# Layer 1's keys for two batches at once, in split parts, with the work laid out over pairs of batches

**Profile.** The page is one execution under the profiler, slowest core; times in us unless marked ns, Lnnn a source line. Parts: engine busy times, 40 slices in busy tenths (PEclk is TensorE's granted clock), DMA queues, the critical chain, the costliest instruction groups (busy, mean ns, idle before and its releaser), DMA issues.

```text
span 1211.4 us, 26800 instructions
## 1 busy us (share of the span) xinstructions
PE 1174.9 (97%) x9280; PEld 1054.2 (87%) x9280; DVE 828.6 (68%) x1618; ACT 913.4 (75%) x3309; POOL 500.9 (41%) x554
## 2 busy tenths in 40 slices
PE   1899999999999999999999999999999999999998
PEld 1788898998898999898999998999988899989886
DVE  4776677766677766677766677766676766776753
ACT  4587777787777787777877777877777877777775
POOL 2444443444443444443443443543533443534422
PEclk7999999999999999999999999999999999999999
DMA  8223311222312223311232212233202223212200
GB/s 283 90 87 95 96 53 60 79 96 96 95 48 67 78 96 96 94 46 62 86 96 96 90 40 69 90 96 96 89 29 75 95 96 95 74 40 79 70 9 18
DMA packets 56059, 98.24 MB, mean 81 GB/s; under 512 B 12652, under 2 KB 43116, under 8 KB 55928
## 3 DMA queue, kind: packets, MB, share of 16 engines
q0 software_dynamic: 9216, 50.34, 12.9%
q1 hardware_dynamic: 46168, 45.69, 11.8%
q10 hardware_dynamic: 544, 0.52, 0.1%
HBM read 80.25 MB, written 16.28 MB: 80 GB/s over the span
## 4 chain that ended last, share of the span: by engine, by line
PE 95%; DVE 2%; DMA 1%; issue 1%; ACT 1%; POOL 0%; POOLq 0%; ACTq 0%
PE turn_ps L878 27%; PE turn_ps L1018 15%; PE score_ps L878 14%; PE c_ps L1002 11%; PE pT_ps L989 9%; PE g_ps L944 9%; PE g_ps L878 7%; PE turn_ps L906 2%; DMA near<-kv_table,row_now 1%; DVE prod L626 0%; DMA kv_table<-kv 0%; ACT probs L485 0%; DVE s L632 0%; POOL near L336 0%; DVE w0kv_lo L745 0%
## 5 line engine op out<-in xcount | busy, mean ns | idle before, releaser
L350 POOL TENSOR_TENSOR probs<-probs,rsum 128x480 f32<-128x480 f32 x256 | 294.3, 1154 | 582.9 <-DVE rsum L721 581.0
L485 ACT ACTIVATE probs<-score_ps,neg_max 128x120 f32<-128x120 f32 x1024 | 355.7, 370 | 3.5 <-DVE neg_max L717 2.6
L495 ACT ACTIVATE pT_sb<-pT_ps 120x512 f32<-120x512 f32 x256 | 154.3, 603 | 103.6 <-PE pT_ps L989 103.6
L485 ACT ACTIVATION_READ_ACCUMULATOR probs<-score_ps,neg_max 128x1 f32 x1024 | 222.4, 217 | 0.0
L717 DVE TENSOR_REDUCE neg_max<-score_ps 128x4 f32<-128x480 f32 x256 | 164.6, 643 | 11.8 <-PE score_ps L878 10.8
L989 PE MATMUL pT_ps<-ident,probs 128*120 128x128 f32 x1024 | 155.3, 274 | 2.1 <-ACT pT_sb L495 1.1
L878 PE MATMUL turn_ps<-x1T_hi,w1q_hi 128*128 128x256 f32 x512 | 152.9, 299 | 0.1
L1018 PE MATMUL turn_ps<-w1o_hi,c_hi 128*128 128x256 f32 x512 | 149.2, 291 | 0.0
L878 PE MATMUL score_ps<-k_hi,q_hi 128*128 128x240 f32 x512 | 143.5, 280 | 1.7 <-ACT probs L485 1.0
L878 PE MATMUL turn_ps<-x1T_hi,w1q_lo 128*128 128x256 f32 x512 | 144.5, 282 | 0.0
L878 PE MATMUL turn_ps<-x1T_lo,w1q_hi 128*128 128x256 f32 x512 | 144.2, 282 | 0.0
(11 more groups left out here) (103 smaller groups left out, 2934.1 us busy)
## 6 DMA issues: line engine op xcount, KB each, us to landing
xT_in<-in_xT SPq DMA_DIRECT2D x32, 256.0 KB, 4.3
x_in<-in_x SPq DMA_DIRECT2D x32, 256.0 KB, 4.4
out<-y SPq DMA_DIRECT2D x32, 256.0 KB, 2.2
kv_table<-kv SPq DMA_DIRECT2D x32, 240.0 KB, 2.4
ctxT_in<-in_ctxT SPq DMA_DIRECT2D x32, 120.0 KB, 4.5
ctx_in<-in_ctx SPq DMA_DIRECT2D x32, 120.0 KB, 5.0
v_sb<-in_w1v SPq DMA_DIRECT2D x1, 1024.0 KB, 5.3
near<-in_w1q SPq DMA_DIRECT2D x1, 1024.0 KB, 8.2
```

Source lines behind the costliest of these rows:

```text
L350: pool.tensor_tensor(p, p, rsum[:, g % 4, :].unsqueeze(2).broadcast_to([P, HG, CTX]), ALU.mult).then_inc(norm_done, 1)
L485: last = act.activation(probs[g % 4][:, h, :], score_ps[g % 2][:, h * CTX:(h + 1) * CTX], ACT.Exp, bias=neg_max[:, g % 4, h:h + 1], accum_ ...
L495: act.activation(pT_sb[0:CTX, hg % 2, :, t * P:(t + 1) * P], pT_ps[0:CTX, :].rearrange("p (h n) -> p h n", h=HG), ACT.Copy).then_inc(pT_do ...
```

**Starting point.**

| what | value |
|---|---|
| device time, median of 3 (lowest to highest) | 1213.41 us (1213.28 to 1214.75) |
| profiled execution: its own time / its span | 1213.25 us / 1211.4 us |
| TensorE matmul busy, whole span | 1174.9 us (97%), 9280 instructions |
| TensorE matmul busy, 300 to 1100 us | 800.00 of 800.00 us, 6356 instructions, granted clock 1.00 |
| ScalarE / VectorE / GpSimd busy | 913.4 / 828.6 / 500.9 us (75 / 68 / 41%) |
| the chain that ended last, by engine | PE 95%, DVE 2%, DMA 1%, issue 1%, ACT 1% |
| keys (`g_ps` from `ctxT_in`, `w1k_sb`) in that chain | 9% |
| first of 40 slices (30.3 us), TensorE busy | 1 tenth; clock granted 0.7 |

**Reference program.**

```python
def layer0(x, ctx, idx, gamma_q, gamma_kv, Wq, Wk, Wv, Wo):        # H = 16, hd = 16
    q = split(rmsnorm(x, gamma_q) @ Wq.T)
    kn = rmsnorm(ctx, gamma_kv)
    k, v = split(kn @ Wk.T), split(kn @ Wv.T)
    mask = abs(ctx_pos - idx[:, :, None]) <= 1
    w = where(mask, square(relu(q @ k.T / sqrt(hd))), 0)
    out = (w / maximum(w.sum(-1), 1e-6)) @ v
    return x + out @ Wo.T

def layer1(h, ctx, wq, wk, wv, wo, norm_w):                        # H = 16, hd = 64
    q = split_heads(rmsnorm(h, norm_w) @ wq)
    k, v = split_heads(ctx @ wk), split_heads(ctx @ wv)            # 256 -> 1024
    return h + merge(softmax(q @ k.T) @ v) @ wo
```

**Change tried.**

- Keys are now made in the same three fp32r products as the rest. `w1k` is split into `w1k_hi` and `w1k_lo`, and the split contexts of an even and an odd batch lie side by side in `cT_hi`/`cT_lo`, so that one matmul streams 2 x 120 columns. `k_hi` and `k_lo` hold two batches.
- `xT_in`, `ctxT_in`, `near` and `prod` go from two buffers to one, and `y` goes: the result is written over `x1`, and `residual0` of a batch waits for the store of the batch two before.
- The four shared PSUM banks are one set that `TURNS` hands out, over two batches. The order of pieces on every engine is written anew for a pair of batches (slot j does batches 2j and 2j+1).
- At the start, `w1q`, `w1k`, `w1v` and `w1o` come in that order through two staging places: each is loaded when the one before it in its place has been split. The splitting of `w1v` moves from VectorE to GpSimd.

```diff
-        w1k_sb = sb("w1k_sb", [P, DC, E1])
+        w1k_hi, w1k_lo = sb("w1k_hi", [P, DC, E1], F32R), sb("w1k_lo", [P, DC, E1], F32R)
-        xT_in = [sb(f"xT_in{u}", [P, DC, T]) for u in range(2)]
+        xT_in = sb("xT_in", [P, DC, T])
-        ctxT_in = [sb(f"ctxT_in{u}", [P, DC, CTX]) for u in range(2)]
+        ctxT_in = sb("ctxT_in", [P, DC, CTX])
-        cT_hi = [sb(f"cT_hi{u}", [P, DC, CTX], F32R) for u in range(2)]
+        cT_hi = sb("cT_hi", [P, DC, 2, CTX], F32R)
-        near = [sb(f"near{u}", [P, TT, NEIGH, 2, D]) for u in range(2)]
+        near = sb("near", [P, TT, NEIGH, 2, D])
-        k_hi, k_lo = sb("k_hi", [P, EC, 2 * CTX], F32R), sb("k_lo", [P, EC, 2 * CTX], F32R)
+        k_hi, k_lo = sb("k_hi", [P, 2, EC, 2 * CTX], F32R), sb("k_lo", [P, 2, EC, 2 * CTX], F32R)
...
-            load_weight(w1v_stage, w1v, w1v_in)
+            load_weight(w1q_stage, w1q, w1q_in)
             store_kv(0, 0)
             load_weight(small_stage[3], w0oT, small_in[3])
-            load_weight(w1q_stage, w1q, w1q_in)
+            sp.wait_ge(w1q_done, 1)
+            load_weight(w1k_stage, w1k, w1k_in)
+            wait(sp, cT_done, 1, 0, 1)
+            wait(sp, xT_done, 1, 0, 1)
             load(1, 1)
-            load_weight(w1k_sb[:, :, :], w1k, w1k_in)
             sp.wait_ge(small_split, 4)
+            load_weight(w1v_stage, w1v, w1v_in)
+            sp.wait_ge(w1v_done, 1)
             load_weight(w1o_stage, w1o, w1o_in)
...
             def next_inputs(c, u):
                 wait(sp, x1_done, 1, c, 1)
                 wait(sp, rs_done, 1, c, 1)
-                wait(sp, xT_done, 1, c, 1)
-                wait(sp, cT_done, 1, c, 1)
-                wait(sp, pe_k, 2, c, 2)
+                wait(sp, xT_done, 1, c + 1, 1)
+                wait(sp, cT_done, 1, c + 1, 1)
                 load(c + 2, u)
...
             def rows_ready(c, u):
                 wait_kv_out(pool, c, u)
                 wait(pool, row_copied, 1, c, 1)
-                wait(pool, vprod_done, 2, c - 2, 2)
+                wait(pool, vprod_done, 2, c - 1, 2)
...
             def residual0(c, u):
                 wait(dve, pe_oW, 1, c, 1)
-                wait(dve, y_done, 2, c - 2, 2)
+                wait(dve, y_out, 16, c - 2, 16)
...
-            def keys(c, u, k):
-                bank = g_ps[:, k * 512:(k + 1) * 512]
-                for n in range(4):
-                    cols = slice((4 * k + n) * P, (4 * k + n + 1) * P)
-                    for ch in range(DC):
-                        last = pe.matmul(bank[:, n * CTX:(n + 1) * CTX], w1k_sb[:, ch, cols], ctxT_in[u][:, ch, :],
-                                         start=ch == 0, stop=ch == DC - 1)
+            def keys(m, q):
+                bank = take_bank(f"K{q}", 2 * m)
+                wait(pe, cT_done, 1, 2 * m + 1, 1)
+                for n in range(2):
+                    cols = slice((2 * q + n) * P, (2 * q + n + 1) * P)
+                    last = split_product(bank[:, n * 2 * CTX:(n + 1) * 2 * CTX],
+                                         [((w1k_hi[:, ch, cols], w1k_lo[:, ch, cols]),
+                                           (cT_hi[:, ch, :, :].rearrange("p a n -> p (a n)"),
+                                            cT_lo[:, ch, :, :].rearrange("p a n -> p (a n)"))) for ch in range(DC)])
                 last.then_inc(pe_k, 1)
...
             def out_high(c):
...
                 if first(c):
                     w1o_high()
...
+            def w1q_high():
                 act.wait_ge(w1q_in, 16)
                 for ch in range(DC):
                     last = act.activation(w1q_hi[:, ch, :], w1q_stage[:, ch, :], ACT.Copy, scale=gamma[:, 2, ch:ch + 1])
                 last.then_inc(w1q_hi_done, 1)
+
+            def more_weights():
+
+                small_high(3, w0o_hi[:, :, :])
+                act.wait_ge(w1k_in, 16)
+                act.activation(w1k_hi[:, :, :], w1k_stage, ACT.Copy).then_inc(w1k_hi_done, 1)
+                act.wait_ge(w1v_in, 16)
+                act.activation(w1v_hi[:, :, :], w1v_stage, ACT.Copy).then_inc(w1v_hi_done, 1)
...
+            def w1v_low():
+
+                pool.wait_ge(w1v_hi_done, 1)
+                pool.tensor_tensor(w1v_lo[:, :, :], w1v_stage, w1v_hi[:, :, :].bitcast(F32), ALU.subtract).then_inc(w1v_done, 1)
```

More of the change, by code:

```diff
@@ L31, with earlier_tenants @@
 EPS0, EPS1, EPS_DEN = 1.1920929e-07, 1e-06, 1e-06
[L34 to L49, removed]
+FIRST_PAIR, LAST_PAIR = -2, NB // 2 + 1
+TURNS = [("q_3", -1, 0), ("oT", 0, 1), ("oW", 0, 1), ("q0", 1, 2), ("v_0", 0, 1), ("v_1", 0, 0), ("xT", 0, 1),
[4 rows of a table added]
+BANK = {(name, c % 2): bank for name, c, bank in TURNS}
+def earlier_tenants():
+    earlier, last = {}, {}
+    for j in range(FIRST_PAIR, LAST_PAIR + 1):
+        for name, c, bank in TURNS:
+            if 0 <= 2 * j + c < NB:
+                earlier[name, 2 * j + c] = last.get(bank)
+                last[bank] = (name, 2 * j + c)
+    return earlier
+EARLIER = earlier_tenants()
 def first(batch):
@@ L269, in next_inputs, with slot @@
                 wait(sp, rs_done, 1, c, 1)
-                wait(sp, xT_done, 1, c, 1)
-                wait(sp, cT_done, 1, c, 1)
-                wait(sp, pe_k, 2, c, 2)
+                wait(sp, xT_done, 1, c + 1, 1)
+                wait(sp, cT_done, 1, c + 1, 1)
                 load(c + 2, u)
[L275 to L283, removed]
+            def slot(j):
+                live = lambda c: 0 <= 2 * j + c < NB
+                more = lambda c: 0 <= 2 * j + c < NB - 2
+                later = lambda c: 1 <= 2 * j + c < NB
+                if live(0):
+                    store(2 * j, 0)
+                if more(2):
+                    next_inputs(2 * j + 2, 0)
+                if later(4):
+                    store_kv(2 * j + 4, 0)
+                if live(1):
+                    store(2 * j + 1, 1)
+                if more(3):
+                    next_inputs(2 * j + 3, 1)
+                if later(5):
+                    store_kv(2 * j + 5, 1)
             slots(sp, slot)
@@ L360, in _ @@
             split_xT(0, 0)
-            def slot(s, u, kind):
-                live = lambda stage: 0 <= kind - stage < NB
-                later = lambda stage: 1 <= kind - stage < NB
-                if live(0):
[L366 to L372, removed]
-                if later(0):
[L374 to L392, removed]
+            pool.memset(k_hi[:, 1, :, :].bitcast(F32), 0.0)
@@ new lines, in slot @@
+            def slot(j):
+                live = lambda c: 0 <= 2 * j + c < NB
+                later = lambda c: 1 <= 2 * j + c < NB
+                if live(-2):
+                    pT_copy(2 * j - 2, 7)
+                if live(-1):
+                    exponentials(2 * j - 1, 1)
+                if live(0):
+                    k_high(j, 0)
+                if live(-2):
+                    c_high(2 * j - 2, 3)
+                if live(-1):
+                    exponentials(2 * j - 1, 2)
+                    exponentials(2 * j - 1, 3)
+                    pT_copy(2 * j - 1, 0)
+                if live(0):
+                    k_high(j, 1)
+                if live(-1):
+                    pT_copy(2 * j - 1, 1)
+                    exponentials(2 * j - 1, 4)
+                    q_high(2 * j - 1, 3)
+                if live(0):
+                    out_high(2 * j)
+                if live(-1):
+                    pT_copy(2 * j - 1, 2)
+                    exponentials(2 * j - 1, 5)
+                    pT_copy(2 * j - 1, 3)
+                if live(0):
+                    squares1(2 * j, 0)
+                if live(1):
+                    layer0_q(2 * j + 1, 1)
+                if live(0):
+                    v_copy(2 * j, 0, 0)
+                    normed1(2 * j, 0)
+                    x1T_high(2 * j)
+                    v_copy(2 * j, 0, 1)
+                if live(-1):
+                    c_high(2 * j - 1, 0)
+                    exponentials(2 * j - 1, 6)
+                if live(0):
+                    k_high(j, 2)
+                if live(-1):
+                    pT_copy(2 * j - 1, 4)
+                if live(0):
+                    q_high(2 * j, 0)
+                if live(-1):
+                    exponentials(2 * j - 1, 7)
+                if live(0):
+                    q_high(2 * j, 1)
+                if live(-1):
+                    c_high(2 * j - 1, 1)
+                if later(2):
+                    squares(2 * j + 2, 0)
+                if live(0):
+                    exponentials(2 * j, 0)
+                if live(-1):
+                    pT_copy(2 * j - 1, 5)
+                if live(0):
+                    exponentials(2 * j, 1)
+                    q_high(2 * j, 2)
+                if live(-1):
+                    pT_copy(2 * j - 1, 6)
+                if live(0):
+                    k_high(j, 3)
+                if live(-1):
+                    c_high(2 * j - 1, 2)
+                    pT_copy(2 * j - 1, 7)
```

(198 more changed lines are left out.)

582 lines of the change are left out of this document (290 added, 292 removed), and 4 rows, old and new, of the table TURNS.

**After the run.** New time over old: 1.0107, so slower.

The changed kernel takes 1226.99 us (median of four, 1223.68 to 1231.06) against 1213.35 us before: 1.0107 times as long, 95% interval 1.0091 to 1.0124. It is slower, where a gain of 21 us was forecast. The profiled execution has a span of 1225.0 us, 13.6 us more than before.

The account below looks back on a forecast made before the run. TensorE was taken to bound the kernel, busy for all of 800 us between 300 and 1100 us. From 1213.4 us, less 28 for cheaper keys, plus 7 for the start, came about 1192 us, range 1183 to 1211 us.

Parts of the forecast that it names:

- The price of the keys: TensorE's key products: 48 fp32r matmuls a pair take about 5.4 us instead of 7.12 us, saving about 28 us over 16 pairs.
- in the steady stage I expect little new idle time: TensorE, steady stage: little new idle time, since the neighbours' gather still starts several pieces ahead of its use.
- The rival: Single-buffered context load starts late, VectorE stands at the next split; TensorE loses 2 us a pair, about 1218 us; slower 0.12.
- The start: Large weights load one behind the other, `w1o` waiting for `w1v`'s split on GpSimd; 5 to 8 us more of start.

**Why the prediction of a gain was wrong.**

The main cause: the keys gave back what was forecast, but two things that the change added took more. In the steady stage the input load now starts late and beside a gather, because its single buffer is freed late: with the piece that frees it moved ahead, and nothing else changed, the kernel took 18.1 us less. At the start the large weights pass one behind the other through two staging places, and the start took 11.8 us more; without the loads and splits of two of these weights it took no longer than before.

- **The price of the keys was right.** The forecast took six matmuls of the same shape, 0.67 us, from the scores. The new block of 12 measures 1.34 us, so 5.4 us a pair of batches against 7.1 us for plain fp32: 1.7 us a pair, about 28 us in the kernel. TensorE bound the steady stage before (800 of 800 us busy), so this was a gain wherever TensorE could keep busy.

- **The step that failed: "in the steady stage I expect little new idle time".** A pair of batches took 73.28 us after and 73.02 us before, so all of the 1.7 us and 0.3 us more were lost: 2.0 us a pair. TensorE idled 18.0 us between 300 and 1100 us, where it had idled none. The forecast argued from the gather of the neighbours, and the gather did arrive in time: VectorE waited for it once, at the start. The load of inputs did not. With one buffer, the load may be issued only when the input before has been split on GpSimd, and that split stood in line behind a normalisation and a root that themselves wait for VectorE. The load then goes out 1.0 us before a gather and lands 8.3 us after its first issue in the median, VectorE stands at the next context (39.3 us in all, 10.5 us of it at the start), and everything behind it on VectorE is late. With that split moved ahead of those two pieces, the load lands after 5.2 us, the kernel took 1208.9 us instead of 1227.0 us, and the pair 72.0 us. How much of this is the earlier issue and how much the way past the gather is open. With the start as it came but without the steady loss, the forecast's own sum would have been 1213.4 - 28 + 11.8, about 1197 us, inside its range of 1183 to 1211 us.

- **The rival was the right mechanism, and "slower" was given 0.12.** The prediction named the load behind the single buffer, VectorE standing at the next split, 2 us a pair and 1218 us. The loss a pair was 2.0 us, though the load carried only some 1.3 us of it. Its time was 9 us short mainly because its sum, 1213.4 - 28 + 32, left out the longer start that the main forecast counted.

- **The start was mis-sized: 5 to 8 us were forecast, 11.8 us came.** The forecast counted `w1o` behind `w1v`. The longer line is `w1q`, then `w1k`, in one staging place, with `w1k`'s split in front of batch 0's first key product on VectorE (32.9 us instead of 29.1 us), and after it the split of `w1v` on GpSimd, in front of the store of batch 1's keys and so of its gather. Putting batch 1's store ahead, the split of `w1v` on VectorE and `w1o` later gave 1.4 us, which is not clear of the spread of the runs; loading batch 1's inputs ahead of `w1k` gave 1.5 us on a kernel without the steady loss. Leaving out the load and the split of `w1k` and `w1v` on that last kernel brought batch 1's result to 135.1 us, against 144.3 us with them, 147.6 us in the changed kernel and 135.8 us before. So these two weights carry the delay; how much of it is the waiting in line, how much the splits and how much the transfer of 2 MB beside the gather is open, and so is what the order over pairs costs by itself, since the kernel before did some of this work too.

- **What was the largest wait, and gave nothing alone.** TensorE's largest steady wait was for layer 0's output sum, 0.78 us a pair. With that sum moved ahead by itself the wait went and the kernel stayed at 1227.4 us: TensorE now waited 12.1 us in all for the residual, which waits for a store of the result, because the result now shares `x1`. With the early split in place the same move was worth 2.8 us, and again the residual's wait (11.6 us) stood behind it. The pair then took 71.85 us, 0.5 us above the 71.3 us that the kernel before less the saving on keys would take. So of the 2.0 us lost a pair, 1.3 us went with the early split, 0.2 us with the early output sum, and 0.5 us were left, with the wait for that store in the chain.

- **1192 us was met, but not by the forecast's terms.** With the split of the input early, the output sum early, batch 1's inputs loaded ahead and no loads or splits of `w1k` and `w1v`, the kernel took 1191.95 us. That is a kernel with work left out, and the agreement is luck: the forecast was 28 us from the keys less 7 us at the start, and the trace of this kernel has a start 0.7 us shorter than before and a pair 1.0 us shorter, not 1.7 us. With all work in, the best of these runs was 1203.4 us, 0.9% faster than before.

Giving the second input buffers back was not tried.

**What to carry to other kernels.**

When a change gives up second buffers, follow each buffer round its loop: what must finish before it is free, on which engine's fixed order that piece stands, and how long the transfer then takes; the piece that frees the buffer belongs as early as its data allow. Look also at what else is in flight when the load goes out. The largest wait of the busiest engine need not be worth its length: another can stand right behind it. The chain of waits over one whole period showed the loop, and moving the piece that frees the buffer confirmed it. Weights that share a staging place form a line, and what stands at its end waits for every load and split ahead of it.

**What the runs showed of the hardware that was not expected.**

VectorE's work on two SBUF tensors can stand still beside GpSimd's arithmetic: the output sum took 2.21 us instead of 0.42 us beside two normalisations (1.94 us), the pair sum 4.64 us instead of 0.42 us beside the split of `w1v` (4.81 us). The output sum waited through both normalisations, not just the one under way. It went the other way where VectorE's piece came first: its product at 647.53 us took 1.06 us (0.96 us alone), and the normalisation issued 0.21 us after it took 1.70 us instead of 0.99 us. The row maxima of the softmax, which read PSUM, took 0.59 to 0.66 us in all 256 cases.

The Trainium skill, "SBUF — State Buffer", section "Who interferes with whom", says that a VectorE instruction with two SBUF inputs contends with a GpSimd instruction that reads SBUF, and that issue order decides which of the two blocks. The trace agrees for a single instruction (4.64 us beside 4.81 us, and the normalisation of 1.70 us); that the block can last over two in a row is this trace's.

Plain transfers landed late when a gather was under way. In the changed kernel the 15 stores of 256 KB issued beside one took 6.5 to 7.5 us and the other 17 took 2.1 to 3.3 us; before, when only one of the 32 stores met a gather, the median was 2.2 us. The loads of inputs took 8.3 us beside the gather and 5.0 us away from it. No run takes the gather away, so this is what stood together in time.
